# Moving attention's first loads and the first group's score maxima ahead of the stage barrier

## The edit

The buffers of split queries and keys, of the maxima and of their three parts move to addresses behind the embedding's buffers, so that they may be written while the embedding runs. SyncE issues the loads of the first four groups (48 DMAs) in the embedding stage, behind the issue of the last store of the split parts. TensorE computes the 16 score tiles of the first group, and VectorE takes their 16 maxima, at the end of their embedding functions. The split of these maxima, the memsets and all else stay in the attention stage.

```diff
--- before.py
+++ after.py
@@ -202,6 +202,8 @@
                     sp.wait_ge(part1, (pair * 2 + s) * 4 + 4)
                     sp.wait_ge(part2, (pair * 2 + s) * 4 + 4)
                     sp.dma_start(split_dram[pair * 2 + s].rearrange("m p c t -> p m c t"), parts[:, s]).then_inc(parts_out[s], 16)
+            for g in range(RING):
+                load_group(sp, g, g, 0)
             for s in range(2):
                 sp.wait_ge(parts_out[s], 16 * (B // 2))
 
@@ -263,6 +265,9 @@
                     dve.tensor_tensor(V[:, bass.ds(b * TT + 2 * h, 2), :], ps[:, 6 + h, :].rearrange("p (t d) -> p t d", d=D),
                                       b_v.unsqueeze(1).to_broadcast((P, 2, D)), ALU.add).then_inc(v_read, 1)
             batches(dve, add_positions, step)
+            dve.sem_inc(max_done, 1)
+            for n in range(16):
+                maximum(dve, 0, n)
 
         def act_embed(act):
             act.wait_ge(identb_ready, 2)
@@ -318,24 +323,32 @@
                     if t % 2:
                         mm.then_inc(v_done, 1)
             batches(pe, turn, step)
-
-
+            pe.wait_ge(part0, B * 4)
+            pe.wait_ge(xT_ready, B)
+            for n in range(8):
+                for odd in range(2):
+                    first_scores(pe, 0, 0, n, odd, 1)
+
+
+        EMBED_END = free[0]
         free[0] = STAGE1
         W_O = take(KC * D).rearrange("p (k d) -> p k d", k=KC)
         RING = 4
         LEAD = 26
-        q6 = take(RING * G4 * S, BF16).rearrange("p (r h t) -> p r h t", r=RING, h=G4)
-        k6 = take(RING * G4 * S, BF16).rearrange("p (r h t) -> p r h t", r=RING, h=G4)
         vaug = take(2 * TT * NH * 32).rearrange("p (s t h e) -> p s t h e", s=2, t=TT, h=NH)
         pT = take(2 * G4 * S).rearrange("p (r h t) -> p r h t", r=2, h=G4)
         raw = take(S)
         context = take(2 * TT * D).rearrange("p (s t d) -> p s t d", s=2, d=D)
         contextT = take(D)
         inverse = take(TT * G4).rearrange("p (t h) -> p t h", h=G4)
+        mt = take(2 * S, BF16).rearrange("p (s t) -> p s t", s=2)
+        assert free[0] <= EMBED_END
+        free[0] = EMBED_END
+        q6 = take(RING * G4 * S, BF16).rearrange("p (r h t) -> p r h t", r=RING, h=G4)
+        k6 = take(RING * G4 * S, BF16).rearrange("p (r h t) -> p r h t", r=RING, h=G4)
         nmax = take(16).rearrange("p (t h) -> p t h", h=G4)
         nrest = take(16).rearrange("p (t h) -> p t h", h=G4)
         msplit = take(2 * TT * G4 * 3, BF16).rearrange("p (s t h c) -> p s t h c", s=2, t=TT, h=G4)
-        mt = take(2 * S, BF16).rearrange("p (s t) -> p s t", s=2)
         MROWS = 3 * G4
         QROWS = SROWS + 3
 
@@ -379,17 +392,18 @@
         GROUPS = B * NG
         PAIR = 2 * NG
 
+        def load_group(sp, g, u, b):
+            j, r = u % NG, u % RING
+
+            if not isinstance(g, int) or g >= RING:
+                sp.wait_ge(s2_done, (g + 1) * 16)
+            for dst, first, which in ((q6, 0, QPART), (k6, 2, KPART)):
+                for n, c in enumerate(which):
+                    src = split_dram[b, first + j // 2, (j % 2) * 64:(j % 2 + 1) * 64, c, :]
+                    sp.dma_start(dst[n * HD:(n + 1) * HD, r], src.rearrange("(h d) t -> d h t", d=HD)).then_inc(qk_in[r], 16)
+
         def sp_attn(sp):
             sp.dma_start(W_O, a["w_o"]).then_inc(wo_in, 16)
-
-            def load(g, u, b):
-                j, r = u % NG, u % RING
-
-                sp.wait_ge(s2_done, (g + 1) * 16)
-                for dst, first, which in ((q6, 0, QPART), (k6, 2, KPART)):
-                    for n, c in enumerate(which):
-                        src = split_dram[b, first + j // 2, (j % 2) * 64:(j % 2 + 1) * 64, c, :]
-                        sp.dma_start(dst[n * HD:(n + 1) * HD, r], src.rearrange("(h d) t -> d h t", d=HD)).then_inc(qk_in[r], 16)
 
             def spread_maxima(g, u):
 
@@ -403,7 +417,8 @@
                     g = pair * PAIR + u
                     if not first or u >= 3:
                         spread_maxima(g - 3, (u - 3) % PAIR)
-                    load(g, u, pair * 2 + u // NG)
+                    if not first or u >= RING:
+                        load_group(sp, g, u, pair * 2 + u // NG)
             step(0, True)
             with sp.Fori(1, B // 2) as pair:
                 step(pair, False)
@@ -420,21 +435,21 @@
                     pool.wait_ge(pv_done, b * 16)
                     pool.tensor_copy(vaug[:, s, :, :, 0:HD], V[:, bass.ds(b * TT, TT), :].rearrange("p t (h d) -> p t h d", d=HD)).then_inc(vaug_ready, 1)
 
+        def first_scores(pe, g, u, n, odd, use):
+
+            r, qt, h = u % RING, n // 2, n % 2 * 2 + odd
+            if n == 0 and not odd:
+                pe.wait_ge(qk_in[r], use * 12 * 16)
+
+            i = g * 16 + n * 2 + odd
+            if i >= 3:
+                pe.wait_ge(max_done, i - 2 + 1)
+            pe.matmul(ps[:, i % 3, :], q6[0:SROWS, r, h, qt * P:(qt + 1) * P], k6[0:SROWS, r, h, :], start=True, stop=True).then_inc(s1_done, 1)
+
         def pe_attn(pe):
-            def maximum(g, u, n, odd, use):
-
-                r, qt, h = u % RING, n // 2, n % 2 * 2 + odd
-                if n == 0 and not odd:
-                    pe.wait_ge(qk_in[r], use * 12 * 16)
-
-                i = g * 16 + n * 2 + odd
-                if i >= 3:
-                    pe.wait_ge(max_done, i - 2 + 1)
-                pe.matmul(ps[:, i % 3, :], q6[0:SROWS, r, h, qt * P:(qt + 1) * P], k6[0:SROWS, r, h, :], start=True, stop=True).then_inc(s1_done, 1)
-
             def maxima(g, u, n, use):
                 for odd in range(2):
-                    maximum(g, u, n, odd, use)
+                    first_scores(pe, g, u, n, odd, use)
 
             def turn_maxima(g, u, residuals):
 
@@ -493,8 +508,6 @@
 
             pe.sem_inc(s2_done, RING * 16)
             pe.sem_inc(pv_done, 16)
-            for n in range(8):
-                maxima(0, 0, n, 1)
             turn_maxima(0, 0, 0)
             for n in range((LEAD - 16) // 2):
                 maxima(1, 1, n, 1)
@@ -512,7 +525,7 @@
                     def look(first, end):
                         for j in range(g * 16 + LEAD + first, min(g * 16 + LEAD + end, GROUPS * 16)):
                             n = j // 16
-                            maximum(n, n % PAIR, j % 16 // 2, j % 2, n // RING + 1)
+                            first_scores(pe, n, n % PAIR, j % 16 // 2, j % 2, n // RING + 1)
 
                     scores(g, u, 0, use)
                     look(0, 1)
@@ -631,15 +644,15 @@
                 act.wait_ge(tile_turned, (B - 1) * TT + t + 1)
                 act.activation(pT[:, 0, t, 0:D], ps[:, t, 0:D], ACT.Copy).then_inc(tile_ready, 1)
 
+        def maximum(dve, g, n):
+            qt, h = n // 4, n % 4
+            i = g * 16 + n
+            dve.wait_ge(s1_done, i + 1)
+            if n == 0:
+                dve.wait_ge(max_steps, g * 6)
+            dve.tensor_reduce(nmax[:, qt, h:h + 1], ps[:, i % 3, :], AX.X, ALU.max, negate=True).then_inc(max_done, 1)
+
         def dve_attn(dve):
-            def maximum(g, n):
-                qt, h = n // 4, n % 4
-                i = g * 16 + n
-                dve.wait_ge(s1_done, i + 1)
-                if n == 0:
-                    dve.wait_ge(max_steps, g * 6)
-                dve.tensor_reduce(nmax[:, qt, h:h + 1], ps[:, i % 3, :], AX.X, ALU.max, negate=True).then_inc(max_done, 1)
-
             def split(g, u, first=False):
 
                 m = msplit[:, u % 2]
@@ -670,12 +683,9 @@
                 dve.tensor_tensor(h, ps[:, bank:bank + 1, 256:512], h, ALU.add).then_inc(o_read, 1)
 
             dve.memset(vaug[:, :, :, :, HD:].rearrange("p s t h e -> p (s t h) e"), 1.0).then_inc(ones_ready, 1)
-            dve.sem_inc(max_done, 1)
-            for n in range(16):
-                maximum(0, n)
             split(0, 0, first=True)
             for n in range(LEAD - 16):
-                maximum(1, n)
+                maximum(dve, 1, n)
 
             def step(pair, first, last):
                 for u in range(PAIR):
@@ -684,7 +694,7 @@
                     for n in range(16):
                         j = g * 16 + LEAD + n
                         if j < GROUPS * 16:
-                            maximum(j // 16, j % 16)
+                            maximum(dve, j // 16, j % 16)
                             if j % 16 == 15:
                                 split(j // 16, j // 16 % PAIR)
                         if n == 0 and (u > NG or not first):
```

## The program it belongs to

```python
B, S = tokens.shape
x = emb[tokens] + pos_enc(S, D)[None, :, :]
qkv = x @ in_proj_w.T + in_proj_b
q, k, v = jnp.split(qkv, 3, axis=-1)
q = q.reshape(B, S, H, DH)          # H = 16 heads of DH = 16
k = k.reshape(B, S, H, DH)
v = v.reshape(B, S, H, DH)
scores = jnp.einsum('bqhd,bkhd->bhqk', q, k) / jnp.sqrt(jnp.float32(DH))
attn = jax.nn.softmax(scores, axis=-1)
ctx = jnp.einsum('bhqk,bkhd->bqhd', attn, v).reshape(B, S, D)
attn_out = ctx @ out_proj_w.T + out_proj_b
```

## Where the time went without the edit

| | before |
|---|---|
| median of 3 runs | 1871.07 us |
| the profiled execution's own time | 1872.83 us |
| span of its trace | 1870.7 us |
| PE (TensorE) busy | 1565.3 us, 84% |
| DVE (VectorE) busy | 1298.5 us, 69% |
| ACT (ScalarE) busy | 926.8 us, 50% |
| POOL (GpSimd) busy | 531.3 us, 28% |

### One profiled run, no edit

One profiled execution on the slowest core, in us unless ns is written; L12 is line 12 of the kernel. 1 busy time (PEld: TensorE's weight loads), 2 busy tenths in 40 slices (PEclk: granted clock), 3 DMA queues, 4 the chain that ended last, 5 costly groups with the idle time before them and its releaser, 6 DMA issues. The chain is left out here.

```text
span 1870.7 us, 27436 instructions
## 1 busy us (share of the span) xinstructions
PE 1565.3 (84%) x7919; PEld 970.6 (52%) x7929; DVE 1298.5 (69%) x2602; ACT 926.8 (50%) x1722; POOL 531.3 (28%) x581
## 2 busy tenths in 40 slices
PE   6859999999997899999985797799992799972970
PEld 3532333333333455666653454699992577761750
DVE  4658888888883258888878588666665689946332
ACT  3544777777775265666654216333330455532430
POOL 3320000000000113333323000566664777002736
PEclk9987999999998999999996799899996799985995
DMA  3542223321210000000000510355564343114785
GB/s 114 170 142 70 60 76 97 90 62 56 66 36 34 1 1 1 23 23 23 23 23 23 222 48 0 93 172 170 166 156 137 99 121 111 37 35 112 196 144 180
DMA packets 103667, 159.47 MB, mean 85 GB/s; under 512 B 17485, under 2 KB 82125, under 8 KB 102861
## 3 DMA queue, kind: packets, MB, share of 16 engines
q1 hardware_dynamic: 83214, 101.96, 16.3%
q0 software_dynamic: 19200, 52.45, 11.7%
q10 hardware_dynamic: 1152, 3.81, 0.6%
HBM read 101.15 MB, written 56.62 MB: 84 GB/s over the span
## 5 line engine op out<-in xcount | busy, mean ns | idle before, releaser
L641 DVE TENSOR_REDUCE arena<-ps 128x1 f32<-128x512 f32 x512 | 322.8, 683 | 56.3 <-PE ps L433 52.4
L591 ACT ACTIVATE arena<-ps 128x512 f32<-128x512 f32 x512 | 291.2, 599 | 96.0 <-PE ps L459 85.4
L1554 POOL DMA_INDIRECT arena<-z_dram,arena x208 | 200.6, 964 | 230.3 <-DVEq L93 130.3
L459 PE MATMUL ps<-arena 99*128 99x512 bf16 x512 | 194.8, 385 | 3.6 <-DMA arena<-arena 3.6
L433 PE MATMUL ps<-arena 96*128 96x512 bf16 x512 | 181.6, 396 | 16.5 <-DMA arena<-split_dram 16.5
L1812 PE MATMUL ps<-arena 128*128 128x128 f32 x1152 | 141.7, 276 | 0.0
L1902 POOL DMA_INDIRECT arena<-y_dram,arena x128 | 125.3, 979 | 44.2 <-issue 37.8
L469 PE MATMUL ps<-arena 128*32 128x512 f32 x1024 | 136.4, 605 | 1.0 <-ACT arena L591 0.5
L1812 PEld LDWEIGHTS ps<-arena 128*128 128x128 f32 x1152 | 135.8, 193 | 0.1
L1008 PE MATMUL ps<-arena 128*128 128x256 f32 x512 | 115.4, 383 | 13.3 <-ACT arena L1107 13.3
L995 PE MATMUL ps<-arena 128*128 128x512 f32 x256 | 117.2, 612 | 9.9 <-ACT arena L1107 6.8
(11 more groups left out here) (263 smaller groups left out, 3064.5 us busy)
## 6 DMA issues: line engine op xcount, KB each, us to landing
y_dram<-arena SPq DMA_DIRECT2D x104, 256.0 KB, 2.3
arena<-split_dram SPq DMA_DIRECT2D x384, 64.0 KB, 2.3
split_dram<-arena SPq DMA_DIRECT2D x8, 1536.0 KB, 5.4
z_dram<-arena SPq DMA_DIRECT2D x16, 512.0 KB, 3.0
zT_dram<-arena SPq DMA_DIRECT2D x8, 512.0 KB
arena<-zT_dram SPq DMA_DIRECT2D x8, 512.0 KB, 7.8
arena<-in_w_gu SPq DMA_DIRECT2D x1, 4096.0 KB, 20.2
out<-arena SPq DMA_DIRECT2D x16, 256.0 KB, 2.5
```

The lines of the kernel that those rows point to most:

```text
L459: pe.matmul(ps[:, 3 + i % 3, :], k6[0:QROWS, r, h, kt * P:(kt + 1) * P], q6[0:QROWS, r, h, :], start=True, stop=True).then_inc(s2_done, 1)
L591: act.activation(pT[:, kt % 2, h, :], ps[:, 3 + (g * 16 + c) % 3, :], ACT.Exp).then_inc(exp_done, 1)
L641: dve.tensor_reduce(nmax[:, qt, h:h + 1], ps[:, i % 3, :], AX.X, ALU.max, negate=True).then_inc(max_done, 1)
L1554: pool.indirect_dma_start(out=self.x[:, s, n, :], out_offset=None, in_=self.source, in_offset=bass.IndirectOffsetOnAxis(ap=self.d.tokens[: ...
```

## Forecast, written ahead of the run

No engine bounds the seam; the path runs over the loads. Barrier at 147.7, plus some 0.4, plus 1.76 put the split at 149.9, about 1.2 us lost; no measurable change forecast, 1872.6 us, range 1870.8 to 1877.

## Measured

The kernel now needs 0.53% more time.

The changed kernel took 1882.16 us (median of 9 runs, 1879.77 to 1888.68) beside 1872.55 us for the kernel before (median of 9 runs beside it, 1870.54 to 1879.08): ratio 1.0053, 95% interval 1.0041 to 1.0064. It is slower by about 10 us, outside the forecast range of 1870.8 to 1877. The traced execution spans 1879.0 us, 8.3 us more than the one of the kernel before.

A forecast was written before the change was run, and what follows sets the result against it.

The forecast's parts named there:

- its sum: Seam of embedding and attention: 147.7, plus some 0.4, plus 1.76 puts the split at 149.9 against 148.72; about 1.2 us lost.
- the first real scores of attention: Start of attention: forecast at 156.7 us, 6.86 us after the split of the maxima, against 155.58 before.
- the 6.86 us from the start of the split to the first scores: Start of attention: the first scores follow the split by 6.86 us, as in the kernel before.
- would end in time for the scores that need its rows: Behind the barrier: GpSimd's memset, 6.92 us, ends near 154.8, just in time for first scores at 156.7.
- the barrier waits for SyncE: Stage barrier: 48 loads issued ahead of it take 22.4 us, so it opens at about 147.7, not 130.4.
- its strongest way to a slower kernel: Load issue stalls behind the last store, or drain waits for loads; barrier opens 150 to 153, about 1877 us; slower 0.26.
- a drain that waits for the loads to land: Stage barrier: other half of the slower case, barrier opens at 150 to 153, about 1877 us; slower 0.26.
- The 5.5 us that the earlier loads could give: End of embedding: loads issued from 125.30 us, not 130.84, would by itself bring the first maxima 5.5 us forward.
- the steady groups behind: Attention after the first groups: untouched, as the ring still frees on the same waits.
- the clock's rise from 1.2 to 2.4 GHz: TensorE, before at 1.2 GHz until about 161 us: rise no sooner than before, moved by 1 to 2 us.
- The first matmuls of the maxima: End of embedding: TensorE starts them from about 132.9 us against 138.38, maxima done at about 143.3.

## Afterwards

### Why the prediction was wrong

It forecast 1872.6 us, about 1.5 us more than before (its sum gave 1.1 to 1.2); measured was a ratio of 1.0053, about 10 us more. In its terms the first real scores of attention, those with the maximum taken off, were to start at 156.7 us, 6.86 us after the start of the split of the maxima. They started at 164.33, 12.26 us after it. Of the 7.6 us between, 5.4 are the split and 2.2 its later start.

**Main cause of the loss: VectorE's split of the first maxima is held by GpSimd.** In the changed kernel the split takes 6.30 us instead of 0.90, because its first instruction, a cast of 128x16 numbers that takes 0.18 us in the kernel before and in the 31 groups behind, waits for the end of GpSimd's 6.92 us memset, and its last for GpSimd's copy. With the memset alone moved into the embedding, the cast took 0.37 us and the ratio to the kernel before was 1.0020 (1.0008 to 1.0032) and not 1.0053 (1.0041 to 1.0064). With the memset of the kernel before delayed by one wait so that it lay over the split, the cast took 4.66 us and that kernel, otherwise as before, took 1.0026 times as long (1.0010 to 1.0042). In all five traces in which a GpSimd instruction runs when the cast is due, the first cast of the split ends 0.04 us after the GpSimd instruction that it overlaps:

| kernel | GpSimd's instruction ends | the cast ends | length of the cast |
|---|---|---|---|
| the change | 156.88 (memset) | 156.92 | 4.85 |
| memset moved into the embedding | 152.55 (copy) | 152.59 | 0.37 |
| loads of two groups ahead of the barrier | 153.92 (memset) | 153.96 | 4.78 |
| both | 149.40 (copy) | 149.44 | 0.31 |
| kernel before, memset delayed | 153.61 (memset) | 153.65 | 4.66 |

This is the step that failed: the 6.86 us from the start of the split to the first scores were carried over from the kernel before as if nothing in them could change. The prediction named the memset and checked only that it would end in time for the scores that need its rows. It did not ask what VectorE does beside it. In the kernel before, that memset ran from 130.41 to 137.33 us, while VectorE had a memset of its own, which was not held, and then nothing: the 16 maxima began at 139.03. The profile of that kernel shows the instruction as harmless, and it was, at that place.

The Trainium skill, page "SBUF — State Buffer", section "Who interferes with whom", says that VectorE and GpSimd share one pair of ports, that GpSimd or a VectorE copy or cast in its two-port mode takes it as an exclusive lock for a whole instruction, and that the other blocks fully. These traces agree, by the ends in the table; the mode in which the cast ran is not seen in them. The section also says that an operation with two SBUF inputs contends with a GpSimd operation that reads SBUF and not with one that only writes it. The traces agree with both halves: such a subtraction beside GpSimd's copy took 0.91 us where it takes 0.19 alone, and the embedding's subtractions and additions beside the memset moved there kept their 0.69 and 1.22 us. It says of reductions that they never contend on trn2. The four from PSUM under the delayed memset kept their 0.60 us, which agrees.

**Second cause, seen but sized too small: the barrier waits for SyncE.** The stage barrier is the point at the end of a stage where every engine waits for all the others. The prediction had the stage barrier open at 147.7 us, as SyncE would issue 48 loads at 0.4675 us each ahead of it. It opened at 149.96, 0.23 us after the last issue. The mechanism was right: with only 24 loads ahead of it, the barrier opened at 147.00, as the last maximum ended, and the first scores came 2.95 us earlier. The size of the term was off: the issues began behind a store of 1536 KB and took 24.46 us instead of 22.4, and the 2.0 us more lie in the first twelve. So the split began at 152.07 and not at 149.9. The prediction named this stall as its strongest way to a slower kernel, with the barrier open at 150 to 153 and about 1877 us. The stall came, but by itself it does not give the measured loss: with the barrier as late and the memset moved away, the ratio was 1.0020, 3.7 us on 1872.55. The other half of that rival, a drain that waits for the loads to land, isn't seen; the loads were landing some 4 us after their issue, and the stage began 0.23 us after the last one.

**What was forecast rightly.** The 5.5 us that the earlier loads could give are lost at the barrier; the way from the end of the split to the first scores is unchanged (5.96 us in both); the steady groups behind are untouched (the loss was 8.75 us at the first scores and 8.55 at the end of attention); the clock's rise from 1.2 to 2.4 GHz moved with the rest, though by 8.4 us, from 161.0 to 169.4, and not by 1 to 2. The first matmuls of the maxima were forecast for 132.9 us and began at 136.66. Behind the store the issue of the first twelve loads lost 2.0 us, and the last of them landed 4.1 us after its issue and not 2.4. That this miss cost nothing follows from the barrier: the maxima were done at 146.93, 3 us before it opened.

**The sum.** The split begins 3.35 us later and takes 5.40 us longer, which makes the 8.75 us at the first scores. With both edits made, the memset in the embedding and 24 loads ahead of the barrier, the first scores came at 157.09, 1.5 us after those of the kernel before, and the ratio was 1.0007 (0.9995 to 1.0019). So these two things account for the loss that the traces show, and without them the early loads and maxima win nothing, because the split and VectorE's 1.76 us memset in front of it still wait for a barrier that cannot open before the maxima are done. A version in which the split and that memset also stand ahead of the barrier was not run.

**What is left between start and end.** The end of attention does not follow the first scores alone; the rise of TensorE's clock from 1.2 to 2.4 GHz counts as well. All in us later than in the kernel before (first scores 155.58, rise 160.96, the copies that end attention 587.87):

| kernel | first scores | rise of the clock | mean of the two | end of attention |
|---|---|---|---|---|
| the change | 8.75 | 8.4 | 8.6 | 8.55 |
| memset moved into the embedding | 3.70 | 1.6 | 2.7 | 2.66 |
| loads of two groups ahead of the barrier | 5.80 | 4.9 | 5.4 | 5.43 |
| both | 1.51 | 2.9 | 2.2 | 2.14 |
| kernel before, memset delayed | 5.49 | 6.1 | 5.8 | 5.89 |

The mean is an estimate: TensorE is busy without a gap from the first scores to the rise, and if it does half as much per us at half the clock, attention ends later by the mean of the two delays. That meets the measured end within 0.1 us in all five. Why the clock rose 3.3 us after the first scores with the memset moved, 6.8 with both edits and 5.4 in the kernel before is not shown.

### What to carry to other kernels

When work is moved across a barrier, list for each engine what it will now do beside the others, not only what it waits for: an instruction that cost nothing under a wait for loads can hold another engine at its new place. A VectorE instruction many times longer than its like, and ending with an instruction of GpSimd, was held here and not slow; moving the GpSimd instruction away tells the two apart. An early issue of DMAs ahead of a barrier was not free, since the barrier waited for the issuing engine; put there only those that the work ahead of the barrier needs.

### What the runs showed of the hardware that was not expected

- VectorE's cast of 128x16 f32 to bf16 in SBUF waits for the rest of a GpSimd memset on only 3 partitions (4.66 to 4.85 us long in place of 0.18, and ended 0.04 us after it). VectorE's own memset of 128x2048 beside the same GpSimd memset kept its 1.76 us, and subtractions and additions with two SBUF inputs beside it kept their 0.69 us (128x512) and 1.22 us (128x1024).
- Loads of 64 KB issued behind a store of 1536 KB never caught up in 20 us: they landed 4.0 to 4.1 us after issue up to the end, at 140 GB/s, where the same loads issued after the store had landed took 2.4 to 2.7 us at the same 140 GB/s. That the queue kept its length because loads left it no faster than they were issued is an inference.
- Behind the same store the first issues themselves stretched, to 1.04, 1.23 and 0.98 us, where none took more than 0.469 us in the kernel before.
